# Pair attention with features on every fourth partition, transfers by 512 tokens, eight unrolled blocks and a batch norm in parts

**Profile.** The page is one execution under the profiler, slowest core; times in us unless marked ns, Lnnn a source line. Parts: engine busy times, 40 slices in busy tenths (PEclk is TensorE's granted clock), DMA queues, the critical chain, the costliest instruction groups (busy, mean ns, idle before and its releaser), DMA issues. The chain is left out here.

```text
span 3080.0 us, 35217 instructions
## 1 busy us (share of the span) xinstructions
PE 2488.2 (81%) x11867; PEld 1402.0 (46%) x11875; DVE 2267.4 (74%) x3046; ACT 1868.9 (61%) x2572; POOL 902.2 (29%) x498
## 2 busy tenths in 40 slices
PE   6699999998899999999999999954366641435998
PEld 3366666663344444444444444322355521423665
DVE  4487777754999999999999999855899921534443
ACT  4365555545888888888888889842455520013443
POOL 1021111111444444444444444300200031102665
PEclk9899999999999999999999999975667775557999
DMA  1000000001000000000000000000011013010000
GB/s 53 11 25 15 18 18 14 14 8 69 1 0 35 1 35 0 34 0 35 0 34 0 35 0 0 0 11 16 10 35 34 21 36 49 5 29 33 16 16 14
DMA packets 17732, 60.16 MB, mean 20 GB/s; under 512 B 1520, under 2 KB 10032, under 8 KB 15664
## 3 DMA queue, kind: packets, MB, share of 16 engines
q1 hardware_dynamic: 17584, 58.29, 6.2%
HBM read 53.04 MB, written 5.24 MB: 19 GB/s over the span
## 5 line engine op out<-in xcount | busy, mean ns | idle before, releaser
L251 PE MATMUL a_ps<-a_x,a_w 128*128 128x512 f32 x1536 | 695.6, 598 | 24.7 <-DVE a_kf L599 12.4
L251 PEld LDWEIGHTS a_ps<-a_x,a_w 128*128 128x128 f32 x1536 | 291.5, 191 | 404.3 <-issue 367.8
L774 POOL TENSOR_TENSOR a_den<-a_qf,a_ksum 128x1024 f32<-128x1024 f32 x128 | 271.2, 2119 | 510.2 <-DVE a_qf L592 473.5
L777 POOL TENSOR_TENSOR a_num<-a_qf,a_kvsum 128x1024 f32<-128x1024 f32 x128 | 295.0, 2304 | 186.1 <-DVE a_kvsum L617 186.0
L2137 DVE TENSOR_REDUCE x_rn<-x_sqk 128x8 f32<-128x512 f32 x256 | 174.3, 681 | 104.8 <-ACT x_sqk L2061 100.6
L2061 ACT ACTIVATE x_sqk<-x_b_k 128x512 f32<-128x512 f32 x256 | 153.1, 598 | 155.8 <-PE x_b_k L1973 149.3
L262 PE MATMUL a_ps<-a_att,a_w 128*128 128x512 f32 x480 | 215.8, 592 | 0.0
L592 DVE SCALAR_TENSOR_TENSOR a_qf<-a_eq,a_qf 128x1024 f32<-128x1024 f32 x128 | 195.4, 1526 | 1.7
L1954 POOL TENSOR_TENSOR x_kn<-x_craw,x_w 128x256 f32<-128x256 f32 x64 | 47.1, 736 | 509.7 <-DVE x_craw L2126 488.1
L445 ACT ACTIVATE a_den<-a_den,consts 128x1024 f32<-128x1024 f32 x128 | 147.0, 1149 | 57.3 <-POOL a_den L774 57.3
L599 DVE SCALAR_TENSOR_TENSOR a_kf<-a_ek,a_ps 128x1024 f32<-128x1024 f32 x128 | 155.5, 1215 | 27.8 <-ACT a_ps L441 23.1
(11 more groups left out here) (417 smaller groups left out, 5480.3 us busy)
## 6 DMA issues: line engine op xcount, KB each, us to landing
a_w<-layers SPq DMA_DIRECT2D x8, 2577.0 KB, 9.2
x_craw<-ctx SPq DMA_DIRECT2D x32, 256.0 KB, 2.6
y_cx<-ctx_t SPq DMA_DIRECT2D x16, 512.0 KB, 3.2
m_w<-experts SPq DMA_DIRECT2D x8, 608.0 KB, 3.8
x_w<-xattn_w SPq DMA_DIRECT2D x1, 2048.0 KB, 7.3
x_all<-x_t SPq DMA_DIRECT2D x1, 1024.0 KB, 4.9
t_scratch<-t_tmp SPq DMA_DIRECT2D x1, 1024.0 KB, 3.9
t_q<-t_scratch SPq DMA_DIRECT2D x4, 256.0 KB
```

Of the source, the lines that this page charges most:

```text
L251: last = nc.tensor.matmul(bank(tile, j), col(par, part * HK + u * P, P), x[:, t0:t0 + BANK], start=True, stop=True)
L774: nc.gpsimd.tensor_tensor(by_batch(den[:, b, :]), by_batch(qf[:, b, :]), bcast(ksum[:, b, :], S), ALU.mult).then_inc(d_ready, 1)
L777: nc.gpsimd.tensor_tensor(by_batch(num[:, b, :]), by_batch(qf[:, b, :]), bcast(kvsum[:, b, :], S), ALU.mult).then_inc(n_ready, 1)
```

**Starting point.**

- time, median of 3 runs: 3089.42 us (3085.68 to 3090.41)
- time of the profiled execution: 3081.74 us
- its span: 3080.0 us
- TensorE matmul busy in the span: 2488.2 us (81%)
- VectorE busy in the span: 2267.4 us (74%)
- mean granted clock of TensorE: 0.882
- matmul records of the scores: 2048, from 2593.0 to 2694.6 us

**Task.**

```python
def _L1_attn_ref(x, Wq, Wk, Wv):
    H = 16
    b, s, d = x.shape
    dkh = DK // H
    dvh = DV // H
    Q = (x @ Wq.T).reshape(H, b, s, dkh)
    K = (x @ Wk.T).reshape(H, b, s, dkh)
    V = (x @ Wv.T).reshape(H, b, s, dvh)
    scores = jnp.einsum('hbqd,hbkd->hbqk', Q, K)
    atten = jax.nn.softmax(scores, axis=-1)
    out = jnp.einsum('hbqk,hbkd->hbqd', atten, V).reshape(b, s, -1)
    y = out + x
    mu = jnp.mean(y, axis=(1, 2), keepdims=True)
    var = jnp.var(y, axis=(1, 2), keepdims=True)
    return (y - mu) / jnp.sqrt(var + EPS)
```

**Modification.** Each slice of 8 features now lies on every fourth partition of the 32 of its group, and the matmuls of the scores take all 32 partitions, of which the other 24 hold zeros. The stage is one program without loops: its layer norm, projection, eight blocks of 32 pairs in each group, and batch norm have no meeting of engines between them. Stores and reads of q, k and v go by 512 tokens of one tensor; the output goes to DRAM in four parts (the last in two halves), and each part of 4 x 128 tokens is read back and normed by itself. Scores, packed q and k, turned v and turned softmax have two buffers. The squares of the layer norm move from GpSimd to ScalarE, and the copies of k after the projection from ScalarE to VectorE. The mean and variance of a batch are summed over tokens on VectorE before the matmul over partitions, and no longer after it.

```diff
@@ -1306,9 +1306,14 @@
 GROUPS = 4
 GTOK = TOK // GROUPS
 PAIR_ROWS = 2 * HEADS
-BLOCKS = 4
+
+
+BLOCKS = 8
 BPAIRS = GTOK // 2 // BLOCKS
 BCOL = BPAIRS * PAIR_ROWS
+ROW_STEP = 4
+CHUNKS = 4
+CTOK = TOK // CHUNKS
...
@@ -1322,247 +1327,387 @@
         sem = ctx.enter_context(semaphores(nc, "t_"))
 
         ones, eps5 = consts["mean"], consts["eps5"]
+        ps = ctx.enter_context(nc.psum_tensor("t_ps", [P, 8 * BANK], F32))
+        scratch = [nc.dram_tensor(f"t_scratch{i}", (P, TOK), F32, kind="Internal").ap() for i in range(4)]
...
-            by_head = [sbi(n + "8", [P, HEADS, GTOK]) for n in "qkv"]
-            staged = [sbi(n + "s", [P, BCOL]) for n in "qkv"]
-            v_rows = sbi("v_rows", [P, BCOL])
-            prob = sbi("prob", [P, BCOL])
-            prob_t = sbi("prob_t", [P, BCOL])
-            red = sbi("red", [P, BPAIRS])
-            o8 = by_head[0]
...
-                        for i in range(3):
-                            sp.wait_ge(kept, 2 * i + 2)
-                            sp.dma_start(scratch[i], qkv_t[i][:, :]).then_inc(stored, 16)
-                            sp.wait_ge(stored, 16 * (i + 1))
-                            if i == 0:
-                                sp.wait_ge(cleared, 3)
-                            for g in range(GROUPS):
-                                sp.dma_start(by_head[i][32 * g:32 * g + DH, :, :],
-                                             scratch[i].rearrange("(j c) t -> c j t", c=DH)[:, :, g * GTOK:(g + 1) * GTOK]
-                                             ).then_inc(spread, 16)
-                        sp.wait_ge(spread, 16 * 3 * GROUPS)
...
-                        scores(0, True)
-                        with pe.Fori(0, BLOCKS - 1) as i:
-                            scores(i + 1)
-                            outputs(i)
-                        outputs(BLOCKS - 1)
...
-                        sp.wait_ge(o_free, BLOCKS + 1)
-                        for g in range(GROUPS):
-                            sp.dma_start(scratch[3].rearrange("(j c) t -> c j t", c=DH)[:, :, g * GTOK:(g + 1) * GTOK],
-                                         o8[32 * g:32 * g + DH, :, :]).then_inc(o_stored, 16)
-                        sp.wait_ge(o_stored, 16 * GROUPS)
-                        sp.dma_start(o_t[:, :], scratch[3]).then_inc(gathered, 16)
-                        sp.wait_ge(gathered, 16)
...
+        wqkv = sb("wqkv", [P, 3, P])
+        q_t, k_t, v_t = qkv_t = [sb(n + "_t", [P, TOK]) for n in "qkv"]
+        by_head = [sb(n + "8", [P, HEADS, GTOK]) for n in "qkv"]
+        q_st, k_st = sb("qs", [P, 2, BCOL]), sb("ks", [P, 2, BCOL])
+        v_st = sb("vs", [P, BCOL])
+        v_rows = sb("v_rows", [P, 2, BCOL])
+        prob = sb("prob", [P, BCOL])
+        prob_t = sb("prob_t", [P, 2, BCOL])
+        red = sb("red", [P, BPAIRS])
+        sums = sb("sums", [P, 4, TOK // S])
+        o8, o_t, square = by_head[0], tmp, q_t
...
+        def scores_of(i):
+            return ps[:, i % 2 * BCOL:(i % 2 + 1) * BCOL]
+
+        out_ps = ps[:, 4 * BANK:4 * BANK + BCOL]
+        mean_ps, var_ps = bank(6), bank(7)
...
+        def turns():
+
+            for s in range(BPAIRS):
+                for g in range(GROUPS):
+                    yield g, (s + g * BPAIRS // GROUPS) % BPAIRS
+
+        def chunk(ap, c):
+
+            return ap[:, :].rearrange("p (g t) -> p g t", g=GROUPS)[:, :, c * P:(c + 1) * P]
+
+        def packed(ap, c):
+
+            return ap[:, of(c)].rearrange("p (g t) -> p g t", g=GROUPS)
+
+        def rows_in(g):
+            return slice(32 * g, 32 * (g + 1), ROW_STEP)
+
+        def in_scratch(i, g, first, last):
+
+            return scratch[i].rearrange("(j c) t -> c j t", c=DH)[:, :, g * GTOK + first:g * GTOK + last]
...
+        with nc.Block() as block:
+            @block.sync
+            def _(sp):
+                sp.dma_start(wqkv[:, :, :], dram["attn1"]).then_inc(w_loaded, 16)
+
+                def store(i, p):
+                    sp.wait_ge(kept[i], p + 1)
+                    sp.dma_start(scratch[i][:, of(p)], qkv_t[i][:, of(p)]).then_inc(stored[i][p], 16)
+
+                def by_heads(i, p):
+                    sp.wait_ge(stored[i][p], 16)
+                    sp.wait_ge(cleared, i + 1)
+                    sp.dma_start(by_head[i][rows_in(p), :, :], in_scratch(i, p, 0, GTOK)).then_inc(spread[i], 16)
+
+                store(0, 0)
+                store(0, 1)
+                store(1, 0)
+                by_heads(0, 0)
+                store(0, 2)
+                store(1, 1)
+                by_heads(0, 1)
+                by_heads(1, 0)
+                store(0, 3)
+                store(1, 2)
+                by_heads(0, 2)
+                by_heads(1, 1)
+                store(1, 3)
+                by_heads(0, 3)
+                store(2, 0)
+                by_heads(1, 2)
+                store(2, 1)
+                by_heads(1, 3)
+                store(2, 2)
+                by_heads(2, 0)
+                store(2, 3)
+                for p in range(1, 4):
+                    by_heads(2, p)
+
+                def store_output(first, last):
+                    for g in range(GROUPS):
+                        sp.dma_start(in_scratch(3, g, first, last), o8[rows_in(g), :, first:last]).then_inc(o_stored, 16)
+
+                stores = 0
+                for c in range(CHUNKS):
+                    if c < CHUNKS - 1:
+                        sp.wait_ge(o_kept, 2 * c + 2)
+                        store_output(c * P, (c + 1) * P)
+                        stores += GROUPS
+                    else:
...
+                            sp.wait_ge(o_kept, 2 * c + 1 + h)
+                            store_output(c * P + h * (P // 2), c * P + (h + 1) * (P // 2))
+                            stores += GROUPS
+                    sp.wait_ge(o_stored, 16 * stores)
+                    sp.dma_start(packed(o_t, c), chunk(scratch[3], c)).then_inc(o_loaded[c], 16)
+
+            @block.gpsimd
+            def _(pool):
+                for t in by_head:
+                    nc.gpsimd.memset(t[:, :, :], 0.0).then_inc(cleared, 1)
+                for i in range(BLOCKS):
+                    if i == 0:
+                        pool.wait_ge(spread[0], 16 * GROUPS)
+                    wait_past(pool, scored, i - 1)
+                    nc.gpsimd.tensor_copy(rows_of(q_st[:, i % 2, :]), heads_of(by_head[0], i)).then_inc(q_staged, 1)
+                    if i == 0:
+                        pool.wait_ge(spread[1], 16 * GROUPS)
+                    nc.gpsimd.tensor_copy(rows_of(k_st[:, i % 2, :]), heads_of(by_head[1], i)).then_inc(k_staged, 1)
+
...
+                def scores(i):
+                    pe.wait_ge(q_staged, i + 1)
+                    pe.wait_ge(k_staged, i + 1)
+                    wait_past(pe, shifted, i - 1)
+                    out = scores_of(i)
+                    for g, n in turns():
+                        c = slice(n * PAIR_ROWS, (n + 1) * PAIR_ROWS)
+                        r = slice(32 * g, 32 * g + 32)
+                        last = nc.tensor.matmul(out[r, c], q_st[r, i % 2, c], k_st[r, i % 2, c], start=True, stop=True)
+                    last.then_inc(scored, 1)
+
+                def outputs(i):
+                    pe.wait_ge(v_turned, i + 1)
+                    pe.wait_ge(p_turned, i + 1)
+                    wait_past(pe, o_kept, i)
+                    for g, n in turns():
+                        c = slice(n * PAIR_ROWS, (n + 1) * PAIR_ROWS)
+                        r = slice(32 * g, 32 * g + 32)
+                        last = nc.tensor.matmul(out_ps[r, c], v_rows[r, i % 2, c], prob_t[r, i % 2, c], start=True, stop=True)
+                    last.then_inc(attended, 1)
+
+                def batch_mean(c):
+                    pe.wait_ge(y_summed, c + 1)
+                    wait_past(pe, mu_set, c)
+                    nc.tensor.matmul(mean_ps[:, 0:nb], ones, sums[:, 0, c * nb:(c + 1) * nb], start=True, stop=True).then_inc(y_mean, 1)
+
+                def batch_var(c):
+                    pe.wait_ge(sq_summed, c + 1)
+                    wait_past(pe, y_logged, c)
+                    nc.tensor.matmul(var_ps[:, 0:nb], ones, sums[:, 2, c * nb:(c + 1) * nb], start=True, stop=True).then_inc(y_var, 1)
+
...
+                scores(0)
+                scores(1)
+                outputs(0)
+                scores(2)
+                outputs(1)
+                scores(3)
+                outputs(2)
+                scores(4)
+                batch_mean(0)
+                outputs(3)
+                scores(5)
+                outputs(4)
+                scores(6)
+                batch_var(0)
+                batch_mean(1)
+                outputs(5)
+                scores(7)
+                outputs(6)
+                outputs(7)
+                batch_var(1)
+                batch_mean(2)
+                batch_var(2)
+                batch_mean(3)
+                batch_var(3)
+
...
+                for i in range(1, 5):
```

(266 more changed lines are left out.)

128 lines of the change are left out of this document (removed).

**Predicted.** The prediction took the opening as bound by transfers and the blocks by TensorE's stream. Savings of 63 us in the opening, 21 in the blocks and 28 in the tail made 112 us: 2977 us, 8 times in 10 between 2953 and 3006.

**After the run.** The kernel now needs 3.9% less time.

The changed kernel takes 2967.04 us (median of 4 runs, 2960.92 to 2973.86), against 3087.55 us (3083.45 to 3090.41) for the kernel before in the same comparison: a ratio of 0.9611, 95% interval [0.9585, 0.9637], 120.5 us less. The forecast was 2977 us.

The account below looks back on a forecast made before the run.

Parts of the forecast that it names:

- the account of the opening: Pair attention before the first scores: 98 us, bound by transfers, to become some 35 us, 63 us saved.
- a spread of 1 MB: Opening, one tensor's read back onto its groups' partitions: from about 20 us to near 5 with rows on every fourth partition.
- The step on TensorE's stream: The four blocks: 141 us to 120, 112 us of bursts and gaps staying, 8 us of bubbles left, 21 us saved.
- The path to a slower kernel: Parts at 5 us each grow TensorE's 32 gaps from 1.57 to 5 us: about 3130 us, chance of slower 0.03.
- The step on the tail: Output store, load and norm at the end: 47 us to 19, only the last quarter left after the blocks, 28 us saved.

**Why the prediction was right, and where its account was not.**

The forecast, 2977 us, is 10 us above the measured 2967.04 us, inside its range; the stage was to save 112 us and saved 119.4 us. The sum held, but the account of the opening did not hold in its sizes, nor that of TensorE's stream in its source. The forecast ended its old opening (98 us) at GpSimd's packing and its new one (35 us) at the first scores. With every window cut at the first scores, its terms are 66 us in the opening, 15 in the stream and 30 in the tail, and the measured 68.4, 18.4 and 32.7: each is 2 to 3 us short.

The main cause of the measured outcome is that TensorE waits far less for q, k and v to go through DRAM: its first scores start 32.8 us into the stage and not 101.1 us, 68.4 of the 119.4 us saved. The forecast gave the placement of the rows (features on every fourth partition) as the first reason, with the parts hiding what is left. The runs show it is not the largest reason. With the placement alone in the kernel before, the opening fell by 32.1 us (101.1 to 69.0), and the whole stage by 48.6 us. With everything but the placement, the opening fell by 49.3 us (to 51.8), and the stage by 87.8 us. What the forecast did not price is how many waits stood behind each other. Put back singly in the changed kernel, three of them cost the stage: the clears behind the layer norm 20.2 us, one tensor after the other 17.5 us, packing that waits for v 8.8 us; adjacent rows cost 31.6 us. Of the opening alone these are 19.1, 10.0, 10.9 and 19.0 us. Such single prices are not shares of the gain: the placement alone and everything else alone save 17.0 us more in sum than both together.

One term was mis-sized: a spread of 1 MB (one tensor's read back onto the partitions of its groups) was to fall from 20 us to about 5. In the kernel before with the features put on every fourth partition it took 8.3 us, 2.8 us of issues and 5.5 us of waiting. The 5 us held only for the flow: between 2555.4 and 2557.8 us of that trace the DMA view has a mean of 196 GB/s, which is 5.4 us for 1.05 MB, but the first bytes come 1.3 us after the first issue, and there are stretches of 78 to 107 GB/s between the first transfers. The opening still came out near the forecast, since stores and reads overlapped: three spreads of 8.3 us and three stores of 3.9 us would take 36.6 us one after another, and the 6.29 MB took 28.9 us, at 218 GB/s, where the kernel before made 77 GB/s.

The step on TensorE's stream was right in its sum and in part wrong in its source. It was to take 112 us of bursts and gaps that neither unrolling nor smaller blocks change, and 8 us of bubbles: 120 us. What could go were waits for softmax, packing and single buffers. The groups in the window of the stream (busy us, mean ns; then idle us before them and what ended it), first of the kernel before, then of the changed one:

```profile
L1443 PE MATMUL t_out<-t_prob_t,t_v_rows 32*32 32x32 f32 x2048 | 31.7, 236 | 32.5 <-issue 25.9 <-DVE t_prob_t L1498 6.7
L1431 PE MATMUL t_scores<-t_ks,t_qs 8*32 8x32 f32 x2048 | 31.5, 236 | 119.9 <-POOL t_ks L1474 86.5 <-issue 33.4
```

```profile
L1507 PE MATMUL t_ps<-t_prob_t,t_v_rows 32*32 32x32 f32 x2048 | 32.7, 237 | 27.0 <-issue 21.1 <-DVE t_prob_t L1645 4.6 <-ACT t_q L1574 1.3
L1497 PE MATMUL t_ps<-t_ks,t_qs 32*32 32x32 f32 x2048 | 32.6, 236 | 40.7 <-issue 26.0 <-POOL t_ks L1471 14.7
```

Without the waits that end with the first score (79.7 us before, 14.7 us after), the 135.4 us of the stream before are 62.7 us busy, 59.3 us of "issue" and 13.4 us of waits for other engines; the 117.0 us after are 64.1, 47.1 and 5.9 us. So 7.5 us came from the waits that were to go, and 12.2 us from the gaps that were to stay. These gaps are not quite waits for nothing: in all but two short ones the trace's DMA queue for instructions has a packet of 16 KB, 36 packets in the stream before and 32 after, and the last of them ends 1.2 to 2.0 us before the next burst. The two longest gaps before, 4.57 and 4.25 us, have two such packets each and stand where the loop over the blocks turns; the changed kernel, which has no loop, has no gap above 2.1 us. The wider matmuls are not the reason: with the placement alone, loops kept, the gaps took 56.2 us. How much of the rest came from unrolling and how much from smaller blocks or second buffers no run shows.

The path to a slower kernel, gaps growing from 1.57 to 5 us beside the transfers, did not open in the changed kernel: 47.1 us over 30 gaps is 1.6 us a gap. With adjacent rows in it, it opened a little: one gap took 9.6 us beside v's transfers, three 2.9 to 3.2 us beside the output's, and the stream 12.5 us more.

The step on the tail was right in kind and 2.5 us too long: 16.5 us against 19. Its length is the same, 16.5 us, in all five runs that changed some other part of the changed kernel, adjacent rows among them; so with the output in parts, the rate of its stores no longer matters to the tail. In the kernel before, where the whole output goes at the end, the placement alone took 13.4 us off the tail, in the store (21.0 to 7.2 us).

**What to carry to other kernels.**

When a stage waits for transfers, list every wait that stands in the chain before its first matmul (clears, whole tensors, the meeting of engines, operands needed later) and price each by undoing it; a faster transfer shortens only its own link. A transfer between DRAM and a few partitions can gain from partitions that lie apart, even if the matmuls then multiply zeros: here the wider matmuls cost TensorE nothing that the trace shows (236 ns a record before and after). Where data can move in parts under other work, their rate matters less: with adjacent rows the tail stayed at 16.5 us. Yet look for gaps that grow beside the parts, as three of TensorE's did, to 2.9 to 3.2 us. A gap called "issue" may have its reason in a DMA queue: here most go with a packet of instructions.

**What was not expected of the hardware.**

An issue of a part (256 KB) onto rows that lie apart held the engine that issues the DMA for about 0.67 us, onto adjacent rows for about 0.3 us, as the median of the four reads of k shows (first the changed kernel, then the one with adjacent rows; the columns are duration in ns, least/median/most, then first and last start):

```profile
L1416 SPq DMA_DIRECT2D t_k<-t_scratch x4: 655/669/677, 2511.8 to 2522.6; - x4
```

```profile
L1416 SPq DMA_DIRECT2D t_k<-t_scratch x4: 268/278/286, 2511.3 to 2534.0; - x4
```

And the rate did not grow in proportion to the spread of the rows: 111, 175 and 218 GB/s over the same 6.29 MB with steps of 1, 2 and 4 rows. Those rates are means over stores and reads together. A spread of 1 MB by itself, with a step of 4 in the kernel before, made 126 GB/s (1.05 MB in 8.3 us, issues and landing in it). By the Trainium skill's page "SBUF — State Buffer" (Door 1: The DMA port swizzle) each of its transfers reaches eight ports, an estimate of 218 GB/s. Once the transfers are under way the trace comes near it, with a mean of 196 GB/s from 2555.4 to 2557.8 us; the 126 GB/s have in them the 1.3 us before the first bytes, slower stretches between the first transfers, and the last landing. The 218 GB/s of the changed kernel's 6.29 MB are another thing, a mean with the stores in it.
